# Attention and MLP on one core: later input groups and two tiles' probabilities turned through DRAM, and TensorE's batches written out

## Chip, core and metric

The kernel runs on one core of one Trainium2 chip. The metric is the device time of one execution in microseconds (us); lower is better. TensorE is called PE, VectorE DVE, ScalarE ACT, GpSimd POOL, and SyncE, which issues most DMAs, SP.

## What is computed

Four sequences (B = 4) of S = 2048 rows, D = 512, in fp32:

```
xn = layernorm(x) * gamma + beta
q, k, v = xn @ Wq, xn @ Wk, xn @ Wv          # one head, 512 wide
a  = softmax(causal(q @ k.T / sqrt(512))) @ v @ Wo
x1 = layernorm(x + (a + x))
h  = silu(silu(x1 @ w1.T) @ w3.T) @ w2.T
out[e] += gate * h                            # top 2 of 8 experts: the index e is a row of the output, 0 to 7
y  = layernorm(x1 + out)
```

The mixture's results land in the first eight rows only, so the second stage computes h for all rows and adds it, gated, into eight of them.

## The kernel before, in words

Every product is made of three fp32r products (`split_product`, lines 348 to 353): operands are split into a rounded part `_hi` and the rest `_lo`, and hi*hi, lo*hi and hi*lo are added in PSUM. So each operand needs a rounding copy (mostly on ACT) and a subtraction (on DVE) before PE may read it. The weights are folded first: M = Wq Wk^T and Wvo = Wv Wo, so that g = xn M takes the place of q (scores are g xn^T) and v already holds the output projection.

A batch has 16 tiles of 128 rows in 4 groups of 4. x must be had turned (features on partitions, `xt_hi`, `xt_lo`, 2048 columns). x comes in pairs of tiles into one buffer `xin` (loaded by ACT's queue); DVE takes statistics, POOL forms scale and shift (`norm_x`), ACT normalises in place. PE turns a pair in two units of four 128x128 transposes (`turn_x`, line 1250; four units a group), ACT applies gamma and beta from PSUM into `affine`, DVE rounds and subtracts (`split_x`). Units 0 and 1 of group g+1 are made in the first tile of group g, units 2 and 3 in its third.

In `tile(b, t)` PE makes the scores of tile t+1 (one chunk per group of keys, up to four), turns the probabilities of tile t chunk by chunk (`turn_probs`, line 1319) and adds them times v (`attend`). After the third tile of a group come the projections of the next one (called the window here): v of its first tile, g, and v of the other three. Probabilities of tiles 8 to 14 (`FAR`, line 71) don't go over PE: SP stores them to DRAM and loads them back with 32x32 blocks moved (four loads per chunk, in runs of 32 elements), and DVE turns the blocks (`STREAM_TRANSPOSE`, line 942).

Behind the attention, `residual` (DVE) adds the doubled x row block in `tok` (four slots, loaded by SP), and `norm_behind` makes both layernorms one tile apart: ACT's first normalisation of tile t gives x1, which SP stores (`store_x1`), the second one of tile t-1 writes over the same slot once that store has landed, and SP stores the output (`store_out`).

The order of the work is written out by hand: each engine's program is a list in program order, with waits on counting semaphores. Each engine runs batches in a hardware loop (`Fori`) whose body begins at tile 7 (`PEELED`); tiles 0 to 6 of batch 0 and 7 to 15 of batch 3 stand outside (for SP the body begins at tile 3). SP's list for a tile is: load `tok`, for `FAR` tiles the stores of all chunks and the loads of two, then `store_x1(t-2)`, `store_out(t-3)`, then the other loads. SP waits in order, and so one late item holds all behind it. Stage 2 (the MLP, on PE lines 1430 to 1495) is not touched.

Of the kernel before, what the change touches and what calls it, by code (L numbers as in the profile page):

```python
# [40 lines left out]
def attention_mlp(nc, x, wq_t, wk_t, wv_t, wo, gamma, beta, w1_t, w3_t, w2_t, wr_t, out):  # L41
# [32 lines left out]
    x1_scratch = nc.dram_tensor("x1_scratch", [B * S, D], F32, kind="Internal").ap()  # L74

    with ExitStack() as whole:
# [44 lines left out]
        rinv = sb("rinv", [P, 2], F32, stage01)  # L121
        xt_hi = sb("xt_hi", [P, DC, S], F32R, stage01)
# [46 lines left out]
        x_loaded = [sem(f"x_loaded{i}") for i in range(2)]  # L169
        x_normed = sem("x_normed")  # L170
        x_turned = sem("x_turned")
# [47 lines left out]

        def turn_bank(n):  # L220
            return TURN0 + n % 2
# [4 lines left out]
        for t in range(TILES):  # L226
            if t < GROUP:
                TURNS.append(("v", t))
            if t % GROUP == GROUP - 1 and t + 1 < TILES:
                TURNS += [("v", t + 1 + j) for j in range(GROUP)]  # L230
            if t not in FAR:
                TURNS += [("p", t, c) for c in range(chunks(t))]
# [130 lines left out]

        NEAR_CHUNKS = [(t, c) for t in range(TILES) if t not in FAR for c in range(chunks(t))]
        FAR_CHUNKS = [(t, c) for t in FAR for c in range(chunks(t))]

        def near(b, t, c):
            return b * len(NEAR_CHUNKS) + NEAR_CHUNKS.index((t, c)) + 1

        def far(b, t, c):  # L370
            return b * len(FAR_CHUNKS) + FAR_CHUNKS.index((t, c)) + 1

        def through_dram(b, t, c):

            tiles_with = [u for u in FAR if chunks(u) > c]
            return b * len(tiles_with) + tiles_with.index(t) + 1

        def p_rows(t, c):

            at = (t % 2 * GROUP + c) * P_BLOCK  # L380
            return p_scratch[at:at + P * width(t, c)]

# [10 lines left out]
        def _(sp):  # L393
            for s in start_at_one:
                sp.sem_inc(s, 1)
            weights = [w.rearrange("(c p) n -> p c n", p=P) for w in (wq_t, wk_t, wv_t, wo)]
# [29 lines left out]

            def tile(b, t, before=True, last=False):
# [4 lines left out]
                if t in FAR:  # L432
                    for c in range(chunks(t)):
                        store_p(b, t, c)
                    for c in range(2):
                        load_p(b, t, c)
# [13 lines left out]
                if t in FAR:  # L450
                    for c in range(2, chunks(t)):
                        load_p(b, t, c)

            for t in range(3):
                tile(0, t, before=False)
            with sp.Fori(0, B - 1) as b:
                for t in range(3, TILES):
                    tile(b, t)
                for t in range(3):
                    tile(b + 1, t)  # L460
            for t in range(3, TILES):
# [27 lines left out]
        def _(pool):  # L489
# [26 lines left out]
            def norm_x(b, pair):  # L516
                n = b * PAIRS + pair
# [11 lines left out]
            def tile(b, t, last=False, before=True):  # L529
# [5 lines left out]
                if k == 3 and g + 2 < GROUPS:  # L535
                    norm_x(b, 2 * (g + 2))
                if k == 3 and g + 2 == GROUPS and not last:
                    norm_x(b + 1, 0)
# [8 lines left out]
                if t == TILES - 1 and not last:  # L547
                    norm_x(b + 1, 2)
                if k == 0 and g + 1 < GROUPS:
                    norm_x(b, 2 * (g + 1) + 1)  # L550
# [8 lines left out]
            for pair in range(FIRST_PAIRS):  # L559
                norm_x(0, pair)  # L560
# [40 lines left out]
        def _(act):  # L601
# [12 lines left out]
            def load_x(b, pair):  # L614
                for slot in range(2):
                    act.dma_start(xin[:, slot, :], x[bass.ds(b * S + (2 * pair + slot) * P, P), :]).then_inc(x_loaded[slot], DMA)

            def turn_x(b, g, u, more=True):

                n = g * XUNITS + u  # L620
                act.wait_ge(xt_ready, 1 + b * (GROUPS * XUNITS) + n)
                act.wait_ge(x_turned, b * (GROUPS * XUNITS) + n + 1)
# [5 lines left out]
                if u % 2 == 1 and more:  # L628

                    if n // 2 + 1 < TILES // 2:  # L630
                        load_x(b, n // 2 + 1)
                    else:
                        load_x(b + 1, 0)
# [9 lines left out]
            def norm_x(b, pair):  # L643
                act.wait_ge(x_shift, b * PAIRS + pair + 1)
                normalise(2, xin[:, 0, :], xin[:, 0, :])
                normalise(3, xin[:, 1, :], xin[:, 1, :]).then_inc(x_normed, 1)
# [18 lines left out]
            def wait_turned(b, t, c):  # L665
                if t in FAR:
# [23 lines left out]
            def turn_probs(b, t, c):  # L690
# [4 lines left out]
                turned_ = pt_f[:, n % 2, 0:w] if t in FAR else psum[:, turn_bank(turn_use(t, c)), 0:w]  # L695
# [13 lines left out]
            def tile(b, t, last=False, before=True):  # L709
# [7 lines left out]
                if chunks(t) > 1:  # L717
                    turn_probs(b, t, 1)
                if more and k == 0:
                    turn_x(b, g + 1, 1)  # L720
                if more and k == 2:
                    turn_x(b, g + 1, 2)
# [8 lines left out]
                if more and k == 1:  # L731
                    norm_x(b, 2 * (g + 1) + 1)
                for c in range(max(chunks(t), n_next)):
                    if c >= 2 and c < chunks(t):
                        turn_probs(b, t, c)
                    if more and k == 2 and c == chunks(t) - 1:
                        turn_x(b, g + 1, 3, more=not (last and g + 2 == GROUPS))
# [6 lines left out]
                    if c == 1 and t == TILES - 2 and not last:  # L744
                        turn_x(b + 1, 0, 1)
                    if c == 1 and t == TILES - 1 and not last:
                        turn_x(b + 1, 0, 3)
                    if c == 2 and t == TILES - 1 and not last:
                        project_g(b + 1, 0)
                if t == TILES - 2:  # L750
                    turn_probs(b, TILES - 1, 0)
                if k == 3 and g + 2 < GROUPS:
                    norm_x(b, 2 * (g + 2))
                if k == 3 and g + 2 == GROUPS and not last:
                    norm_x(b + 1, 0)
# [4 lines left out]
                if more and k == 2:  # L760
                    project_v(b, GROUP * (g + 1))
                    project_g(b, g + 1)
                    for j in range(1, GROUP):
                        project_v(b, GROUP * (g + 1) + j)
                if t == TILES - 1 and not last:
                    exp_first(b)
                    norm_x(b + 1, 2)
# [22 lines left out]
            load_x(0, 0)  # L790
            weights_to_hi(0, range(1))
            norm_x(0, 0)
            weights_to_hi(0, range(1, 2))
            act.wait_ge(affine_loaded, 2 * DMA)
            turn_x(0, 0, 0)
            weights_to_hi(0, range(2, 3))
            turn_x(0, 0, 1)
# [3 lines left out]
            norm_x(0, 1)  # L801
            turn_x(0, 0, 2)
            turn_x(0, 0, 3)
# [3 lines left out]
            norm_x(0, 2)  # L807
# [55 lines left out]
        def _(dve):  # L863
# [40 lines left out]
            def norm_x(b, pair):  # L904
                for s in range(2):
                    dve.wait_ge(x_loaded[s], b * (TILES // 2 * DMA) + (pair + 1) * DMA)
                statistics(lambda s: xin[:, s - 2, :], 2, 4, x_variance)
# [22 lines left out]
            def split_probs(b, t, c):  # L930
                n, w = BEFORE[t] + c, width(t, c)
                dve.wait_ge(pt_hi_ready, b * CHUNKS + n + 1)
                turned_ = pt_f[:, n % 2, 0:w] if t in FAR else psum[:, turn_bank(turn_use(t, c)), 0:w]
# [49 lines left out]
            def tile(b, t, last=False, before=True):  # L983
# [7 lines left out]
                if t in FAR:  # L991
# [3 lines left out]
                if t != TILES - 1:  # L995
                    split_probs(b, t, 0)
                if t in FAR:
                    turn_probs(b, t, 1)
                if more and k == 0:
# [4 lines left out]
                if chunks(t) > 1:  # L1004
                    split_probs(b, t, 1)
                if more and k == 0:
                    split_x(b, g + 1, 1)
                if more and k == 2:
# [11 lines left out]
                if t in FAR:  # L1020
                    for c in range(2, chunks(t)):
                        turn_probs(b, t, c)
                        split_probs(b, t, c)
                if k == 3 and g + 2 < GROUPS:
                    norm_x(b, 2 * (g + 2))
                if k == 3 and g + 2 == GROUPS and not last:
                    norm_x(b + 1, 0)
# [8 lines left out]
                if t == TILES - 1 and not last:  # L1036
                    split_x(b + 1, 0, 3)
                if t == TILES - 1 and not last:
                    norm_behind(b, t - 1)
                if chunks(t) > 2 and t not in FAR:  # L1040
# [5 lines left out]
                if t == TILES - 1 and not last:  # L1046
                    split_g(b + 1, 0)
                if chunks(t) > 3 and t not in FAR:
                    split_probs(b, t, 3)
                if t == TILES - 2:  # L1050
                    split_probs(b, TILES - 1, 0)
                if t == TILES - 1 and last:
                    turn_x1(0, 2)
                    turn_x1(0, 3)
                    split_wr()
                if more and k == 2:
# [5 lines left out]
                if more and k == 0:  # L1062
                    norm_x(b, 2 * (g + 1) + 1)
# [3 lines left out]
            def batch(b, last):  # L1067
# [10 lines left out]
                else:  # L1078
                    row_bias(b + 1, 0)
                    norm_x(b + 1, 2)  # L1080
# [21 lines left out]
            norm_x(0, 0)  # L1102
# [6 lines left out]
            norm_x(0, 1)  # L1109
# [7 lines left out]
            norm_x(0, 2)  # L1117
# [119 lines left out]
        def _(pe):  # L1237
# [13 lines left out]
            def turn_x(b, g, u):  # L1251

                n = g * XUNITS + u
                if u % 2 == 0:
                    pe.wait_ge(x_normed, b * (TILES // 2) + n // 2 + 1)
# [63 lines left out]
            def turn_probs(b, t, c):  # L1319
                if t in FAR:  # L1320
# [24 lines left out]
            def tile(b, t, last=False, before=True):  # L1345
# [8 lines left out]
                if t != TILES - 1:  # L1354
                    turn_probs(b, t, 0)
                if more and k == 0:
                    turn_x(b, g + 1, 0)
                if t + 1 < TILES:
                    score(b, t + 1, chunks(t + 1) - 1)
                if more and k == 0:  # L1360
                    turn_x(b, g + 1, 1)
                if more and k == 2:
                    turn_x(b, g + 1, 2)
# [4 lines left out]
                for c in range(chunks(t)):  # L1368
# [6 lines left out]
                    if more and k == 2 and c == chunks(t) - 1:  # L1375
# [150 lines left out]
```

## Time and profile before

| | us |
|---|---|
| device time, median of 3 runs | 1636.32 (1636.14 to 1638.45) |
| device time of the profiled execution | 1635.72 |
| its span, first to last instruction | 1633.9 |
| PE busy | 1615.7 (99%) |
| DVE busy | 885.7 (54%) |
| ACT busy | 681.0 (42%) |
| POOL busy | 283.8 (17%) |

The share of an engine is its busy time over the span. Matmuls are pipelined and their ends are modelled, so rows of one product show more than the distance to the next start. The granted clock of PE was 1.00 of 2.4 GHz throughout. Attention (four batches) takes about three quarters of the span, stage 2 the rest.

### The profile page before, as it was taken

The numbers are of one execution on the slowest core, as the hardware profiler recorded it, in microseconds if no ns is written. First come the engines' busy times: TensorE is split into PE (matmuls) and PEld (weight loads), VectorE is DVE, ScalarE is ACT, GpSimd is POOL, SyncE is SP. The second block draws the span as 40 slices with busy tenths as digits, with TensorE's granted clock in tenths as the row PEclk, the third lists the DMA queues.
The fourth block names the chain that finished last, engine by engine and source line by source line (L and its number), as shares of the span: only waits on it lengthen the run. The fifth ranks groups of instructions, "written<-read, shape, count | busy, mean of one in ns | idle before, by whom it ended". The sixth has DMA issues, their size and how long they took to land.

```text
span 1633.9 us, 23601 instructions
## 1 busy us (share of the span) xinstructions
PE 1615.7 (99%) x7591; PEld 1335.6 (82%) x7591; DVE 885.7 (54%) x2296; ACT 681.0 (42%) x1301; POOL 283.8 (17%) x491
## 2 busy tenths in 40 slices
PE   9999999999999999999999999999999999999998
PEld 7888888888888888888888888888878888888886
DVE  5564645565364555455455545545565656556563
ACT  5443433353343344343333434343344444444442
POOL 1120201121120112121101212010131221212211
PEclk9999999999999999999999999999999999999999
DMA  4111625321154432123535123253664313223100
GB/s 161 59 61 52 155 76 139 100 94 56 60 136 104 113 94 95 54 91 107 134 85 123 61 76 104 78 138 97 157 133 63 51 26 51 37 40 51 26 0 8
DMA packets 365766, 136.64 MB, mean 84 GB/s; under 512 B 317008, under 2 KB 321104, under 8 KB 365664
## 3 DMA queue, kind: packets, MB, share of 16 engines
q1 hardware_dynamic: 354768, 116.48, 28.5%
q10 hardware_dynamic: 10896, 18.90, 3.6%
q8 instruction: 53, 0.87, 0.2%
q14 instruction: 49, 0.40, 0.1%
HBM read 79.73 MB, written 55.59 MB: 83 GB/s over the span
## 4 chain that ended last, share of the span: by engine, by line
PE 80%; issue 10%; DVE 4%; ACT 2%; POOL 2%; DMA 1%; ACTq 0%; POOLq 0%; SPq 0%; DVEq 0%
PE psum L351 25%; PE psum L353 25%; PE psum L352 25%; PE psum L1326 1%; PE psum L1262 1%; PE psum L1437 1%; PE psum L1436 1%; POOL rstd L512 1%; PE psum L1445 1%; PE psum L1444 1%; DVE pt_lo L934 1%; ACT affine L625 1%; ACT tok L641 0%; DMA raw<-in_wk_t 0%; DVE xt_hi L915 0%
## 5 line engine op out<-in xcount | busy, mean ns | idle before, releaser
L351 PE MATMUL psum<-xt_hi,g_hi 128*128 128x512 f32 (+3 forms) x640 | 237.5, 371 | 0.4 <-DVE g_lo L923 0.4
L353 PE MATMUL psum<-xt_lo,g_hi 128*128 128x512 f32 (+3 forms) x640 | 229.6, 359 | 0.0
L352 PE MATMUL psum<-xt_hi,g_lo 128*128 128x512 f32 (+3 forms) x640 | 229.3, 358 | 0.0
L351 PE MATMUL psum<-v_hi,pt_hi 128*128 128x512 f32 x544 | 220.8, 406 | 6.2 <-DVE pt_lo L934 3.9
L353 PE MATMUL psum<-v_lo,pt_hi 128*128 128x512 f32 x544 | 212.8, 391 | 0.0
L352 PE MATMUL psum<-v_hi,pt_lo 128*128 128x512 f32 x544 | 212.7, 391 | 0.0
L509 POOL TENSOR_TENSOR var_eps<-meanvar,eps 128x2 f32<-128x2 f32 (+1 forms) x97 | 18.9, 195 | 1005.4 <-DVE meanvar L901 1004.3
L946 DVE TENSOR_REDUCE rowmax<-psum 128x1 f32<-128x512 f32 (+3 forms) x160 | 97.1, 608 | 149.1 <-PE psum L353 147.7
L820 ACT ACTIVATE act_f<-psum 128x512 f32<-128x512 f32 x128 | 76.7, 599 | 199.7 <-PE psum L353 199.1
L641 ACT ACTIVATE tok<-tok,shift,rstd 128x512 f32<-128x512 f32 x128 | 97.5, 809 | 104.1 <-POOL shift L514 103.8
L590 POOL TENSOR_TENSOR expo<-euler,shifted 128x32 f32<-128x32 f32 x16 | 86.9, 5429 | 282.1 <-DVE shifted L1163 282.1
L696 ACT ACTIVATE pt_hi<-pt_f 128x512 fp32r<-128x512 f32 (+2 forms) x96 | 55.4, 578 | 191.0 <-DVE pt_f L942 190.4
L351 PEld LDWEIGHTS psum<-xt_hi,g_hi 128*128 128x128 f32 x640 | 121.1, 189 | 17.1 <-issue 0.7
L352 PEld LDWEIGHTS psum<-xt_hi,g_lo 128*128 128x128 f32 x640 | 120.7, 189 | 15.9
L353 PEld LDWEIGHTS psum<-xt_lo,g_hi 128*128 128x128 f32 x640 | 120.3, 188 | 15.9
L351 PEld LDWEIGHTS psum<-v_hi,pt_hi 128*128 128x128 f32 x544 | 102.2, 188 | 34.6 <-DVE pt_lo L934 11.3
L353 PEld LDWEIGHTS psum<-v_lo,pt_hi 128*128 128x128 f32 x544 | 102.2, 188 | 22.6
L352 PEld LDWEIGHTS psum<-v_hi,pt_lo 128*128 128x128 f32 x544 | 102.4, 188 | 18.3
L679 ACT ACTIVATE probs<-psum,bias 128x512 f32<-128x512 f32 (+3 forms) x157 | 97.1, 623 | 28.5 <-DVE bias L953 12.4
L927 DVE TENSOR_TENSOR v_lo<-psum,v_hi 128x512 fp32r<-128x512 f32 x64 | 44.1, 689 | 119.5 <-ACT v_hi L663 119.5
L923 DVE TENSOR_TENSOR g_lo<-psum,g_hi 128x512 fp32r<-128x512 f32 x64 | 44.3, 692 | 118.7 <-ACT g_hi L638 118.7
L351 PE MATMUL psum<-wvo_hi,h_hi 128*128 128x512 f32 x256 | 101.7, 397 | 2.0 <-DVE h_lo L1153 2.0
(149 smaller groups left out, 3400.6 us busy)
## 6 DMA issues: line engine op xcount, KB each, us to landing
xin<-in_x ACTq DMA_DIRECT2D x64, 256.0 KB, 2.8
tok<-in_x SPq DMA_DIRECT2D x64, 256.0 KB, 2.7
x_scratch<-tok SPq DMA_DIRECT2D x64, 256.0 KB, 2.2
out_dram<-tok SPq DMA_DIRECT2D x64, 256.0 KB, 2.3
p_scratch<-probs SPq DMA_DIRECT2D x64, 256.0 KB, 2.0
probs<-p_scratch SPq DMA_DIRECT2D x256, 64.0 KB, 2.5
x_in<-x_scratch SPq DMA_DIRECT2D x64, 256.0 KB, 4.3
p_scratch<-probs SPq DMA_DIRECT2D x16, 192.0 KB, 1.9
```

The source lines that it names most:

```text
L351: pe.matmul(o, ws, ms, start=first, stop=False, skip_group_check=True)
L352: pe.matmul(o, w_lo, ms, start=False, stop=False, skip_group_check=True)
L353: return pe.matmul(o, ws, m_lo_, start=False, stop=last, skip_group_check=True)
L509: pool.tensor_tensor(var_eps[:, a:z], meanvar[:, a:z, 1], eps[:, o], ALU.add).then_inc(rooted, 1)
L590: pool.tensor_tensor(expo[:], euler[:], shifted[:], ALU.pow).then_inc(exp_ready, 1)
L641: return act.activation(o, y, ACT.Identity, bias=shift[:, slot:slot + 1], scale=rstd[:, slot:slot + 1])
L679: act.activation(probs[:, at:at + w], psum[:, c, 0:w], ACT.Exp, bias=bias[:, t % 2:t % 2 + 1], scale=SCALE, accum_out=sums4[:, t % 2, c:c ...
L696: act.activation(pt_hi[:, n % 2, 0:w], turned_, ACT.Copy).then_inc(pt_hi_ready, 1)
L820: act.activation(act_f[:, n % 2, :], psum[:, bank, :], ACT.Silu)
L923: dve.tensor_tensor(g_lo[:, j, :], psum[:, j, :], g_hi[:, j, :], ALU.subtract).then_inc(g_ready, 1)
L927: dve.tensor_tensor(v_lo[:, tile, :], psum[:, turn_bank(v_use(tile)), :], v_hi[:, tile, :], ALU.subtract).then_inc(v_ready, 1)
L946: return dve.tensor_reduce((rowmax if chunks(t) == 1 else rowmax4)[:, c:c + 1], psum[:, c, 0:width(t, c)], AX.X, ALU.max)
```

## The change

- x of groups 1 to 3 (in batch 0 of group 3 alone) is no longer turned on PE. After its normalisation SP stores a pair to DRAM (`xn_scratch`, one store of 512 KB), later loads a group back in 16 loads of 64 KB with 32x32 blocks moved (`load_xq`), into the place of `xt_lo`; DVE turns it into the place of `xt_hi` (`turn_xq`), ACT applies gamma and beta back (`affine_x`), DVE rounds and subtracts (`split_xq`). DVE and ACT do this one window ahead: group 2 in tile 2, group 3 in tile 6, group 1 of the next batch in tile 15.
- Pairs come in another order (`ORDER`), the normalisations stand at other places of the lists (`pair_at`), and SP loads most pairs instead of ACT.
- Probabilities of tiles 3 and 7 go through DRAM too, and DVE turns them inside the window before their tile (`IN_WINDOW`).
- PE's loop over batches becomes a Python loop, so its instructions are written out three times; the other engines keep theirs. SP's loop body now begins at tile 7.

The diff, cut to its core. What all engines share:

```diff
-    FAR = range(2 * GROUP, TILES - 1)
+    FAR = [(t, c) for t in range(TILES) for c in range(chunks(t)) if (t in (GROUP - 1, 2 * GROUP - 1) or 2 * GROUP <= t < TILES - 1)]
...
+        IN_WINDOW = (GROUP - 1, 2 * GROUP - 1)
...
+        EARLY = (6, 7)
+        FIRST_ORDER = (0, 1, 2, 3, 6, 7, 4, 5)
+        ORDER = (2, 3, 4, 0, 1, 5, 6, 7)
+        FIRST_PE_GROUPS = 3
+        def in_dram(first, g):
+            return g >= (FIRST_PE_GROUPS if first else 1)
...
+        def load_pair(engine, b, pair):
+            for slot in range(2):
+                engine.dma_start(xin[:, slot, :], x[bass.ds(b * S + (2 * pair + slot) * P, P), :]).then_inc(x_loaded[slot], DMA)
+        def pair_at(b, t, first, last):
+            if first:
+                pair = {0: 3, 1: 6, 2: 7, 3: 4, 4: 5}.get(t)
+                return None if pair is None else (b, pair, True)
+            if t < PEELED:
+                pair = {1: 6, 3: 7}.get(t)
+                return None if pair is None else (b, pair, False)
+            pair = {7: 2, 9: 3, 10: 4, 12: 0}.get(t)
+            return None if pair is None or last else (b + 1, pair, False)
```

SP's new helpers:

```diff
+            def store_xn(b, pair, first=False):
+                sp.wait_ge(x_normed, normed_before(b, pair, first) + 1)
+                sp.dma_start(pair_rows(xn_scratch, b, pair), x_pair(pair, first)).then_inc(xn_stored, DMA)
+            def next_pair(b, pair, behind):
+                sp.wait_ge(xn_stored, stored_with(b, behind) * DMA)
+                load_pair(sp, b, pair)
+            def load_xq(b, g, parts=range(DC)):
+                rows_of = xn_scratch[bass.ds(b * S + g * (GROUP * P), GROUP * P), :].rearrange("(t j) (c q i) -> q j c t i", j=LANES, q=QUADRANTS, i=LANES)
+                for c in parts:
+                    for q in range(QUADRANTS):
+                        sp.dma_start(xt_b[q * LANES:(q + 1) * LANES, c, columns(g)].rearrange("j (t i) -> j t i", i=LANES),
+                                     rows_of[q][:, c]).then_inc(xq_loaded[g], DMA)
```

SP's `tile`, behind the load of `tok`:

```diff
+                if t < PEELED and before:
+                    if t == 0:
+                        store_xn(b, 5)
+                        next_pair(b, 6, behind=5)
+                        load_xq(b, 2, range(2))
+                    if t == 1:
+                        load_xq(b, 2, range(2, DC))
+                    if t == 3:
+                        next_pair(b, 7, behind=6)
+                    if t == 5:
+                        store_xn(b, 7)
...
+                if t >= PEELED and not last:
+                    if t == 7:
+                        load_pair(sp, b + 1, 2)
+                    if t == 12:
+                        store_xn(b + 1, 4)
+                    if t == TILES - 1:
+                        sp.wait_ge(scores_ready, b * CHUNKS + CHUNKS)
+                        load_xq(b + 1, 1)
```

SP's `tile`, at its end:

```diff
+                if t == 2 and before:
+                    store_xn(b, 6)
+                if t == 5:
+                    sp.wait_ge(xn_stored, stored_with(b, 7) * DMA)
+                    load_xq(b, 3)
...
+                if not last:
+                    if t == 8:
+                        store_xn(b + 1, 2)
+                    if t == 9:
+                        next_pair(b + 1, 3, behind=2)
+                    if t == 11:
+                        store_xn(b + 1, 3)
+                        next_pair(b + 1, 4, behind=3)
+                    if t == 12:
+                        next_pair(b + 1, 0, behind=4)
```

DVE's new transpose:

```diff
+            def turn_xq(b, g, c):
+                dve.wait_ge(xq_loaded[g], (b + 1 if g == GROUPS - 1 else b) * (DC * LOADS))
+                dve.transpose(xt_a[:, c, columns(g)], xt_b[:, c, columns(g)]).then_inc(xq_turned, 1)
```

DVE's `tile`, the window (ACT's has the same order):

```diff
                 if more and k == 2:
-                    split_x(b, g + 1, 3)
                     split_v(b, GROUP * (g + 1))
+                    if slot and at_projection(t, not before):
+                        norm_x(*slot)
+                    if g + 2 < GROUPS and in_dram(not before, g + 2):
+                        for part in range(DC):
+                            turn_xq(b, g + 2, part)
+                        for part in range(DC):
+                            split_xq(b, g + 2, part)
                     split_g(b, g + 1)
-                    for j in range(1, GROUP):
+                    window = range(chunks(t + 1)) if t + 1 in IN_WINDOW else ()
+                    for c in window:
+                        turn_probs(b, t + 1, c)
+                    split_v(b, GROUP * (g + 1) + 1)
+                    for c in window:
+                        split_probs(b, t + 1, c)
+                    for j in range(2, GROUP):
                         split_v(b, GROUP * (g + 1) + j)
```

PE's `tile` and its loop:

```diff
-                if t != TILES - 1:
+                if t != TILES - 1 and t not in IN_WINDOW:
                     turn_probs(b, t, 0)
-                if more and k == 0:
-                    turn_x(b, g + 1, 0)
+                on_pe = not before and not in_dram(True, g + 1)
+                if on_pe and k == 0:
+                    turn_x(b, g + 1, 0, first=True)
...
-            with pe.Fori(0, B - 1) as b:
+            for b in range(B - 1):
                 batch(b, False)
```

## Rows read from the trace of the kernel before

**Rows 1.** Page: busy time of PE and its weight loads, share of the span

```profile
PE 1615.7 (99%) x7591; PEld 1335.6 (82%) x7591; DVE 885.7 (54%) x2296; ACT 681.0 (42%) x1301; POOL 283.8 (17%) x491
```

**Rows 2.** Groups by line, PE's transposes: xcount | busy us, mean ns | idle before

```profile
L1262 PE MATMUL psum<-ident,xin 128*128 128x128 f32 x256 | 38.6, 273 | 1.5 <-ACT affine L625 1.0
L1326 PE MATMUL psum<-ident,probs 128*128 128x128 f32 x208 | 33.2, 273 | 0.5 <-ACT probs L679 0.5
```

**Rows 3.** Timeline, PE: start us, us, what, count; four transposes and what follows

```profile
331.55 0.60 PE L1326 MATMUL psum<-ident,probs 128*128 128x128 f32 x4
331.90 0.49 PE L351 MATMUL psum<-v_hi,pt_hi 128*128 128x512 f32 x1
332.23 0.39 PE L352 MATMUL psum<-v_hi,pt_lo 128*128 128x512 f32 x1
332.46 0.39 PE L353 MATMUL psum<-v_lo,pt_hi 128*128 128x512 f32 x1
```

**Rows 4.** Timeline, PE in tiles 4 and 8 of batch 1: idle time in brackets

```profile
401.37 0.50 PE L351 MATMUL psum<-v_hi,pt_hi 128*128 128x512 f32 x1 [0.39 <-DVE pt_lo L934]
...
472.49 0.50 PE L351 MATMUL psum<-v_hi,pt_hi 128*128 128x512 f32 x1 [0.23 <-DVE pt_lo L934]
```

**Rows 5.** Line 1262 alone: what ended PE's idle time (us, times)

```profile
  ACT xin L641: 1.6, 4
```

**Rows 6.** Windows: stretch, us, busy (x) by engine, clock, DMA share, GB/s

```profile
400.58:471.87 71.29, 70.90 (x349) 59.14 (x347) 37.33 (x93) 29.79 (x60) 12.17 (x28) 1.00 0.30 92
...
988.20:1059.29 71.09, 70.69 (x349) 59.22 (x347) 37.44 (x93) 29.65 (x60) 12.13 (x28) 1.00 0.29 91
```

**Rows 7.** Timeline, DVE: pair statistics, the loop's branch, tile 10's window

```profile
336.82 1.29 DVE L897 BATCH_NORM_STATS2 stats<-xin 128x6 f32<-128x512 f32 x2
...
450.83 0.75 DVE L965 SCALAR_TENSOR_TENSOR tok<-psum,rinv,tok 128x512 f32<-128x512 f32 x1 [2.85 <-issue]
...
508.82 0.69 DVE L927 TENSOR_TENSOR v_lo<-psum,v_hi 128x512 fp32r<-128x512 f32 x1 [3.19 <-ACT v_hi L663]
515.62 0.69 DVE L923 TENSOR_TENSOR g_lo<-psum,g_hi 128x512 fp32r<-128x512 f32 x1 [6.11 <-ACT g_hi L638]
```

**Rows 8.** Groups by line and form, DVE: block transposes and casts

```profile
L942 DVE STREAM_TRANSPOSE pt_f<-probs 128x512 f32<-128x512 f32 x64 | 45.1, 705 | 9.0 <-PE psum L353 9.0
...
L915 DVE CAST xt_hi<-affine 128x512 fp32r<-128x512 f32 x64 | 28.6, 447 | 24.0 <-ACT affine L625 23.7
```

**Rows 9.** Timeline, SP: DMA issues of tile 11, batch 1, and of stage 2

```profile
499.21 6.43 SPq L408 DMA_DIRECT2D p_scratch<-probs  x3
505.78 5.36 SPq L416 DMA_DIRECT2D probs<-p_scratch  x8
...
512.33 2.65 SPq L416 DMA_DIRECT2D probs<-p_scratch  x4
...
1246.63 4.99 SPq L361 DMA_DIRECT2D x_in<-x_scratch  x4
```

**Rows 10.** Page: DMA issues, xcount, KB each, median us to landing

```profile
xin<-in_x ACTq DMA_DIRECT2D x64, 256.0 KB, 2.8
...
x_scratch<-tok SPq DMA_DIRECT2D x64, 256.0 KB, 2.2
...
x_in<-x_scratch SPq DMA_DIRECT2D x64, 256.0 KB, 4.3
```

**Rows 11.** Timeline, ACT at the start of batch 1

```profile
339.90 1.52 ACT L641 ACTIVATE xin<-xin,shift,rstd 128x512 f32<-128x512 f32 x2 [2.60 <-POOL shift L514]
...
350.64 1.52 ACT L641 ACTIVATE tok<-tok,shift,rstd 128x512 f32<-128x512 f32 x2 [1.99 <-POOL shift L514]
352.07 0.36 ACT L696 ACTIVATE pt_hi<-psum 128x256 fp32r<-128x256 f32 x1
```

**Rows 12.** Timeline, SP at the start of batch 1

```profile
347.49 0.33 SPq L421 DMA_DIRECT2D x_scratch<-tok  x1
```

**Rows 13.** Timeline, PE: first product of tile 1's attention, batch 1

```profile
353.03 0.47 PE L351 MATMUL psum<-v_hi,pt_hi 128*128 128x512 f32 x1
```

More of the change, by code:

```diff
@@ L534, in tile @@
                 pool.tensor_tensor(y, y, y, ALU.add).then_inc(res_doubled, 1)
[L535 to L538, printed above, removed]
+                slot = pair_at(b, t, not before, last)
+                if slot and at_middle(t, not before):
+                    norm_x(*slot)
                 if t == TILES - 2 and not last:
@@ L559, in _ @@
             for pair in range(FIRST_PAIRS):
-                norm_x(0, pair)
+                norm_x(0, pair, first=True)
             for t in range(PEELED):
@@ L612, in fold_to_hi, with turn_x @@
                     act.activation((m_hi, wvo_hi)[pair][:, n % DC, :], psum[:, fold_bank(n), :], ACT.Copy).then_inc(fold_hi, 1)
[L614 to L622, printed above, removed]
+            def turn_x(b, g, u, first=False, then_load=None):
+                act.wait_ge(xt_ready, 1 + b * (GROUPS * XUNITS) + g * XUNITS + u)
+                act.wait_ge(x_turned, turned_before(b, g, u, first) + 1)
                 for k in range(2):
@@ L627, in turn_x, with affine_x @@
                 last.then_inc(affine_ready, 1)
[L628 to L633, printed above, removed]
+                if then_load is not None:
+                    load_pair(act, b, then_load)
+            def affine_x(b, g, c):
+                act.wait_ge(xq_turned, dram_groups_before(b, g) * DC + c + 1)
+                act.activation(xt_b[:, c, columns(g)], xt_a[:, c, columns(g)],
+                               ACT.Identity, bias=beta_sb[:, c:c + 1], scale=gamma_sb[:, c:c + 1]).then_inc(affine_ready, 1)
             def project_g(b, g):
@@ L730, in tile @@
                     norm_behind(b, t - 2)
-                if more and k == 1:
-                    norm_x(b, 2 * (g + 1) + 1)
+                slot = pair_at(b, t - 1, not before, last) if t else None
+                if slot and at_end(t - 1, not before):
+                    norm_x(*slot)
                 for c in range(max(chunks(t), n_next)):
@@ L735, in tile @@
                         turn_probs(b, t, c)
-                    if more and k == 2 and c == chunks(t) - 1:
-                        turn_x(b, g + 1, 3, more=not (last and g + 2 == GROUPS))
+                    if on_pe and k == 2 and c == chunks(t) - 1:
+                        turn_x(b, g + 1, 3, first=True, then_load=2 * (g + 2) if g + 2 < FIRST_PE_GROUPS else None)
                     if c < n_next:
@@ L751, in tile @@
                     turn_probs(b, TILES - 1, 0)
[L752 to L755, printed above, removed]
+                slot = pair_at(b, t, not before, last)
+                if slot and at_middle(t, not before):
+                    norm_x(*slot)
                 if t and t < TILES - 2:
@@ L994, in tile @@
                     chunk_max(b, t + 1, c)
-                if t != TILES - 1:
+                if t != TILES - 1 and t not in IN_WINDOW:
                     split_probs(b, t, 0)
-                if t in FAR:
+                if (t, 1) in FAR and t not in IN_WINDOW:
                     turn_probs(b, t, 1)
-                if more and k == 0:
+                on_pe = not before and not in_dram(True, g + 1)
+                slot = pair_at(b, t, not before, last)
+                if on_pe and k == 0:
                     split_x(b, g + 1, 0)
@@ L1036, in tile @@
                 if t == TILES - 1 and not last:
+                    for part in range(DC):
+                        turn_xq(b + 1, 1, part)
                     split_x(b + 1, 0, 3)
```

254 lines of the change are left out of this document (169 added, 85 removed).

## Prediction

> **What bounds the kernel now.** I read the page's busy line first: TensorE (PE) works 99% of the span and no other engine reaches 55% [rows 1]. So I looked for PE work that can go and for waits that could come. PE's own waits are few and short, so the work comes first: the groups by line show what the diff takes from PE, out of 256 transposes of x and 208 of probabilities [rows 2]. Their printed means (273 ns) overlap one another, so I priced them from start to start in PE's timeline: four transposes begin at 331.55, the next product at 331.90, the one after it at 332.23, while products otherwise start 0.23 us apart. A group of four thus costs 0.35 plus the 0.10 that the next start is late, 0.45 us; over all such groups I count a median of 0.44 [rows 3]. Last I read SP's queue, because the change puts most of its new work there.
>
> The sum is made against the profiled execution (span 1633.9, device time 1635.7 us); the median of the runs shown is 0.6 us above it.
>
> **What goes.** Of 64 x groups of four, 24 stay (12 in batch 0, 4 in each later batch) and 40 go; of the probabilities, tile 3 (one group) and tile 7 (two) go in each batch, 12 groups. 52 x 0.44 = 22.9 us, all of it on PE's path.
>
> Two kinds of stalls go with them. Where a moved x unit sat ahead of a split on VectorE (DVE), PE idled 0.39 us in tile 4 (three batches) and 0.23 in tile 8 (four); by starts these are 0.56 and 0.39, so 2.1 to 3.2, I take 2.7 [rows 4]. PE also waited for the normalised x in front of a transpose, 1.6 us in four places, of which three go: 1.0 [rows 5]. After these nothing seems late next at those places: the splits that PE then wants stand first on DVE, though in tile 8 by a margin of a tenth only.
>
> The loop: the stretch from tile 4 to tile 8 takes 71.29 us with PE's branch back in it and 71.09 without [rows 6]. Two branches: 0.4 us. PE's instructions are else the same. DVE's own branch back shows as 2.85 us of idle time with "issue" as its end, and DVE's loop stays [rows 7]. The Trainium skill (Runtime: NRT & Kernel Launch, Instruction fetch mechanics) says that a taken branch breaks the sequential prefetch and stalls until the target page has come. By that rule, at DVE's price, PE would gain 5.7 us in place of 0.4 (1623.8 in the end); PE's rows decide for 0.4.
>
> Gain in all: 22.9 + 2.7 + 1.0 + 0.4 = 27.0 us.
>
> **What is added beside other work.** A group of x that comes from DRAM costs DVE four transposes more (0.705 each); the casts and subtractions, 4 x (0.45 + 0.69), were there already, as were ScalarE's (ACT) affines [rows 7, 8]. They sit in the projections' window (96 products, about 22 us of PE). By tile 10's window, which began at 505.3, DVE is free from 4.2 us after the start until the first g part comes at 10.3 [rows 7]; tile 6's is alike. Four transposes end at 6.8, the splits at 11.2; the four g splits then run back to back and end at 15.1, as before. Tile 7's two transposes and the split of the next v follow until 18.4, and PE needs that v's bank at 19.0: covered by 0.6. If that cover is gone the cost is what DVE is late, once a window. For the group that is turned at a batch's end the burst of 16 loads holds SP for 10.7 us (0.67 each, [rows 9]) from the last score of the batch on, some 5 us ahead of DVE's request; the splits end just before the next row maximum. I take 0 for both; the bounds are 0 and 0.6 us a window.
>
> **What is added on the path: SP's queue.** SP runs in order and each 64 KB load of 128-byte runs holds it 0.67 us (eight in 5.36) [rows 9]. Sixteen are issued for each x group, and two places put ACT or DVE behind SP.
>
> (a) Tile 10's window, batches 0 to 2. DVE, GpSimd (POOL) and ACT now normalise x pair 4 inside it, ahead of the g splits. SP loads that pair only at the end of its tile 11, behind the third store of tile 11's probabilities (near 505.3 in batch 1), 12 loads, two stores, the store of pair 3 and its landing. In before's clock: that third store comes about 3.4 us sooner (an estimate: ACT's exponent no longer waits for two affine units of 1.0 us each and for the second one's transposes); the last of the 12 loads ends at 514.98 - 3.4 = 511.6 [rows 9]. Pair 3's store 0.4, landing 2.2 for half its size [rows 10], I take 2.5: 514.5. Two loads 0.9, landing 2.8 [rows 10]: 518. From there statistics to ACT's start take 3.1 us (336.82 to 339.90), two normalisations 1.5 [rows 7, 11]: 522.6. Behind them on ACT stand four g copies (0.5 apart) and the copy of v 13, then DVE's split 0.7: 526.0. PE wants that bank for v 15: the window's first projection ended 0.8 ahead of its split at 508.82 [rows 7], so at 508.0; 0.9 earlier for two x units, and 72 products of 0.227 on, that is 523.5. The wait is 2.5 us; bounds 0 (pair there in time) and 5 (nothing comes sooner). Three times: 7.5 us.
>
> (b) Start of batches 1 to 3. Pair 5 is normalised at 341.4 [rows 11]; only then SP stores it (0.4, landing 2.7), loads pair 6 (0.9) and issues eight loads for group 2 (5.4): 350.8. Behind those stands the store of tile 14's x1, until now at 347.49 [rows 12]. It lands at 353.2, and ACT's second normalisation of the pair at 350.64 needs that, since it writes over the same rows [rows 11]. Then 0.7, the copy 0.4, the split 0.4 and hand-overs of 0.2: PE starts tile 1's attention at 354.9. Before it started at 353.03 [rows 13]; without tile 0's two x units it wants 352.1. Wait: 2.8. The second eight loads hold SP from 353.9 to 359.3, tile 15's x1 lands at 361.7, and by the same steps tile 2's attention starts at 363.6 where PE (354.9 + 1.4 + 0.3 + 3.0 + 2.7) wants 362.3: 1.3. Together 4.1, bounds 0 and 7.5 (a landing of 4.3 [rows 10] for each of the two stores). Three times: 12.3 us.
>
> I take both middles because every step has its own row nearby. Later in a batch SP is late too, but what it brings there is asked for several us afterwards. Nothing is taken off the last batch's tail.
>
> Net: 27.0 - 7.5 - 12.3 = 7.2 us. Profiled 1628.5; median 1636.3 - 7.2 = 1629.1.
>
> **The rivals.** *SP is not in the way.* The later stage's loads, four times the size, are issued at 4.99 us for four [rows 9], a third as long per run. If an x load's issue takes half of 0.67, the first eight end at 348.1, x1 lands before ACT wants it and (b) falls to about 0.3; with (a) as it stands 27.0 - 7.5 - 0.9 = 18.6, so 1617.7; with (a) gone too 1610. Against it: the probabilities' loads have the x loads' shape and size, and all take 0.67.
>
> *Slower: the landings grow.* One mechanism, SP's round trips through DRAM behind bursts of 128-byte runs. The later stage's 256 KB loads in such runs land after 4.3 us, x in long runs after 2.8, a plain store after 2.2 [rows 10]. If the two x1 stores of (b) and the pair load of (a) each take 2 us more than I gave them, that is 6 us a batch, 18 in all: 1647; at the 1.5 us between 4.3 and 2.8 it is 13.5: 1642.6. It decides from 2.4 us a batch, where the gain is used up. For it: bursts of 8 to 16 loads now stand where x's own stores and loads run. Against it: today's x1 stores follow eight such loads in tiles 8 to 13, and PE waits for nothing there. The Trainium skill (DMA: Bandwidth & Descriptors, Specifications) wants runs of at least 512 bytes for line rate, below which an engine reads, modifies and writes; the rows on landings go its way, the rows on the tiles do not.
>
> *No change:* PE's transposes go but the two waits eat them whole, (a) at 4 and (b) at 5. That is inside my bounds: 1636.
>
> **How the numbers follow.** The forecast with its two waits, a net of 4 to 13 us (own range 1623 to 1633): 0.5. SP not in the way: 0.2 (1609 to 1622). No change: 0.12. Slower by growing landings or a third wait of that kind: 0.18, half of it under 1641. A measurement of this kernel tells some 0.2% (3.3 us) from nothing, so faster means under 1633.0 and slower over 1639.6; with the forecast's upper edge spilling into the middle, faster is 0.66, same 0.14, slower 0.20. The range 1611 to 1641 leaves out the best end of one rival and the upper half of the other.
>
> **What would show each step.** Transposes of x: 96, of probabilities: 160; PE's busy time 20 to 25 us less. In tile 10's window of the first three batches PE idles 2 to 3 us before its last v projection, with DVE's v split named as releaser, and DVE's statistics wait for x's landing. At the start of batches 1 to 3 PE idles before tile 1's and tile 2's attention, released by the split of the turned probabilities, and ACT stands at its second normalisation. Wrong: no idle time at those two places (then near 1610), waits of PE for x parts or g in the windows of tiles 2 and 6, which I price at nothing, or an idle PE behind its unrolled code.

## The result and the profile after

| kernel | time, median (us) | runs | ratio to before, 95% interval |
|---|---|---|---|
| before | 1636.43 (1635.68 to 1638.48) | 8 | |
| after | 1638.74 (1635.38 to 1643.97) | 8 | 1.002 (1.0011 to 1.003) |

The change makes the kernel 0.1 to 0.3% slower. 1629.1 was forecast. 1638.7 lies inside the range of 1611 to 1641, but the sign is wrong. The runs after also spread over 8.6 us where those before spread over 2.8. The profiled run after is the fastest of its eight: 1635.4 us, against 1635.7 in the profiled run before.

The work has gone, as the page's busy line and the two groups of transposes show; they answer to [rows 1, 2].

```profile
PE 1597.9 (98%) x7383; PEld 1319.8 (81%) x7383; DVE 913.7 (56%) x2348; ACT 670.0 (41%) x1261; POOL 280.8 (17%) x491
```

```profile
L1516 PE MATMUL psum<-ident,probs 128*128 128x128 f32 x160 | 26.6, 277 | 0.0
L1452 PE MATMUL psum<-ident,xin 128*128 128x128 f32 x96 | 14.5, 273 | 0.9 <-ACT affine L757 0.9
```

PE is 17.8 us less busy and has 208 instructions fewer, yet the span is only 0.4 us shorter (1633.5). I had forecast 20 to 25 us less busy time; what is missing is products that took longer (6.4 us, below). So I look at what PE waits for. This is the view of waits of the kernel after: what waited for what, us in all, times, the longest.

```profile
PE psum L361 <- DVE v_lo L1091: 11.9, 3, 4.4
PE psum L361 <- DVE pt_lo L1098: 9.6, 8, 2.4
PE psum L1594 <- POOL mask_bf L636: 2.3, 1, 2.3
PE psum L361 <- DVE h_lo L1343: 2.0, 2, 1.5
```

The first row is place (a), the last v projection of tile 10's window in batches 0 to 2. The second is mostly place (b), the start of batches 1 to 3. By starts, (a) costs 4.47, 4.59 and 3.29 us, 12.35 in all; (b) costs 2.30, 2.58 and 2.09 ahead of tile 1's attention and 1.09, 0.35 and 0 ahead of tile 2's, 8.4 in all. Together they are 20.75 us.

That still leaves a gain. What takes the rest stands in PE's timeline behind the wait (start, us, instruction, idle time in brackets) and in the windows around it (stretch, us, busy time of PE, its weight loads, DVE, ACT and POOL, PE's granted clock, DMA share, GB/s).

```profile
522.60 0.39 PE L362 MATMUL psum<-wvo_hi,xt_lo 128*128 128x512 f32 x1
522.82 0.39 PE L363 MATMUL psum<-wvo_lo,xt_hi 128*128 128x512 f32 x1
527.64 0.80 PE L361 MATMUL psum<-wvo_hi,xt_hi 128*128 128x512 f32 x1 [4.43 <-DVE v_lo L1091]
528.24 0.63 PE L362 MATMUL psum<-wvo_hi,xt_lo 128*128 128x512 f32 x1
528.66 0.63 PE L363 MATMUL psum<-wvo_lo,xt_hi 128*128 128x512 f32 x1
529.09 0.63 PE L361 MATMUL psum<-wvo_hi,xt_hi 128*128 128x512 f32 x1
```

```profile
512.00:522.80 10.80, 10.80 (x49) 8.96 (x48) 1.53 (x5) 0.33 (x1) 1.60 (x5) 1.00 0.47 140
522.80:527.60 4.80, 0.41 (x2) 0.00 (x0) 3.10 (x6) 4.10 (x8) 0.63 (x1) 0.96 0.28 109
527.60:531.10 3.50, 3.46 (x9) 2.81 (x10) 0.58 (x1) 0.00 (x0) 0.00 (x0) 0.57 0.00 0
531.10:541.00 9.90, 9.90 (x54) 8.76 (x54) 4.77 (x8) 1.23 (x2) 0.00 (x0) 1.00 0.00 0
```

Ahead of the wait products start 0.227 us apart, behind it 0.427. The granted clock is 1.00 (2.4 GHz), then, after 4.8 us in which PE worked 0.41, it is 0.57: nearly the whole stretch at 1.2 GHz. After that it is 1.00 again. In this run four of the six long waits, two at (a) and two at (b), are followed by such a stretch; 29 products start late in them, by 6.4 us together. The kernel before has no such stretch in its batches. The other runs of the kernel after have more of it: the mean granted clock is 0.996 at 1635.4 us, 0.993 to 0.995 at 1637 to 1643, and 0.991 at 1643.5 and 1644.0. The clock does not order all of them: the run of 1642.9 us has 0.994.

### The profile page after: what moved, and what is told of

It reads as the page before. It is cut to its first block, busy times and chain, and to the rows that moved or that the text cites. A ratio compares the mean times of both kernels' runs of the same rounds, so it can differ in the third digit from the quotient of the medians.

```text
span 1633.5 us, 23758 instructions
## 1 busy us (share of the span) xinstructions
PE 1597.9 (98%) x7383; PEld 1319.8 (81%) x7383; DVE 913.7 (56%) x2348; ACT 670.0 (41%) x1261; POOL 280.8 (17%) x491
## 4 chain that ended last, share of the span: by engine, by line
PE 63%; issue 26%; POOL 4%; DVE 3%; ACT 2%; DMA 1%; SPq 1%; POOLq 0%; ACTq 0%; DVEq 0%
PE psum L361 20%; PE psum L363 19%; PE psum L362 19%; POOL rstd L650 2%; PE psum L1629 1%; PE psum L1630 1%; ACT tok L775 1%; PE psum L1637 1%; PE psum L1638 1%; PE psum L1516 1%; SPq L518 1%; DVE stats L1043 1%; POOL shift L652 1%; DMA beta_sb<-in_beta 0%; POOL var_eps L647 0%
## 5 line engine op out<-in xcount | busy, mean ns | idle before, releaser
L831 ACT ACTIVATE pt_hi<-pt_f 128x512 fp32r<-128x512 f32 (+2 forms) x108 | 62.9, 584 | 219.9 <-DVE pt_f L1106 219.2
L361 PE MATMUL psum<-wvo_hi,xt_hi 128*128 128x512 f32 x256 | 101.5, 397 | 11.9 <-DVE v_lo L1091 11.9
```

The costliest lines, as they stand in the source:

```text
L361: pe.matmul(o, ws, ms, start=first, stop=False, skip_group_check=True)
L831: act.activation(pt_hi[:, n % 2, 0:w], turned_, ACT.Copy).then_inc(pt_hi_ready, 1)
```

## The experiments

My theory (W): the transposes bring the forecast gain; SP's late round trips at (a) and (b) and the fall of PE's clock behind them give it back. Its rivals: the clock has another reason, so that a wait costs its own length only (C); or the gain is lost elsewhere, in VectorE's new work or PE's longer code (U).

| kernel | median (us) | ratio to before, 95% interval | granted clock of the profiled run |
|---|---|---|---|
| after | 1638.74 | 1.0020 (1.0011 to 1.0030) | 0.996 |
| e_a: (a) undone | 1621.83 | 0.9913 (0.9899 to 0.9927) | 0.997 |
| e_b: (b) undone | 1631.14 | 0.9965 (0.9951 to 0.9978) | 0.994 |
| e_ab: both undone | 1611.57 | 0.9846 (0.9832 to 0.9859) | 1.000 |
| e_warm: waits filled with products | 1635.41 | 0.9989 (0.9980 to 0.9998) | 0.998 |
| e_best: both, loads dealt out | 1609.13 | 0.9833 (0.9819 to 0.9846) | 0.998 |
| e_hold: e_ab and a made wait | 1629.20 | 0.9963 (0.9950 to 0.9977) | 0.994 |
| e_hold_warm: that wait filled | 1623.70 | 0.9925 (0.9912 to 0.9939) | 1.000 |
| e_loop: before, PE without a loop | 1636.12 | 1.0001 (0.9992 to 1.0010) | 0.999 |
| e_x_only: e_best, tiles 3 and 7 on PE | 1613.81 | 0.9859 (0.9843 to 0.9876) | 0.999 |

**Place (a) alone.** SP stores pair 3 and loads pair 4 earlier within its tile 11:

```
 at the head of tile 11:    + store_xn(b + 1, 3)
 behind the far stores:     + next_pair(b + 1, 4, behind=3)
 at the end of tile 11:     - store_xn(b + 1, 3); next_pair(b + 1, 4, behind=3)
```

> Place (a) alone is undone: SyncE stores pair 3 ahead of tile 11's probabilities and loads pair 4 behind their stores and ahead of their loads, in place of behind all of it. Theory W (SyncE's late round trips make two waits, and TensorE's granted clock falls after some of them): the waits ahead of the last v projection of tile 10's window go (4.47, 4.59 and 3.29 us in the changed kernel's profile, 12.35 in all), and with them the half-speed stretches that followed two of them (some 1.65 us each, more of them in its slower runs): 1638.7 - 12.4 - 3 to 6 = 1620 to 1623. The waits at the start of batches 1 to 3 (8.4 us) stay. Rival C (waits cost their own length only, the clock falls for another reason, say dense code): 1626, granted clock still about 0.995. Rival U (the unrolled code or VectorE's new work ate the gain elsewhere): under 5 us gained, 1634 or more.

Measured 1621.8, as W has it (1620 to 1623; C had 1626): 16.9 us less, of which the waits explain 12.35. SP's timeline in this version:

```profile
493.68 0.41 SPq L507 DMA_DIRECT2D xn_scratch<-xin  x1
494.19 2.62 SPq L486 DMA_DIRECT2D p_scratch<-probs  x3
497.43 0.88 SPq L435 DMA_DIRECT2D xin<-in_x  x2
```

Pair 3 is stored ahead of the probabilities, and pair 4 is loaded at 497.4, before the window begins at 498.6. PE's three waits are gone, and no slow stretch is left there; two remain at (b).

**Place (b) alone.** SP issues the x1 and output stores first:

```
 tile 0, 1, ahead of the stores:  - load_xq(b, 2, ...)
 tile 0, 1, behind the stores:    + load_xq(b, 2, range(2 * t, 2 * t + 2))
```

> Place (b) alone is undone: in tiles 0 and 1 SyncE issues the x1 and output stores first and the bursts of eight loads for group 2 behind them. Theory W: the waits ahead of tile 1's and tile 2's attention go (6.97 + 1.4 us over three batches) and the half-speed stretches after tile 1's (two in the profiled run): 1638.7 - 8.4 - 3 to 5 = 1625 to 1627. The waits in tile 10's window stay at 3 to 5 us each. Rival C: 1630, clock about 0.995 still. Rival U: under 4 us gained, 1635 or more.

Measured 1631.1 at a clock of 0.994: over W's 1625 to 1627, and nearest to C's 1630 at 0.995. By its time alone this run speaks for C. What PE waited for in it:

```profile
PE psum L361 <- DVE v_lo L1090: 13.1, 3, 5.1
PE psum L361 <- DVE pt_lo L1097: 4.7, 6, 1.3
```

Tile 1's wait is gone, but other waits grew. Tile 2's are 0.76, 1.08 and 0.90 us (2.7 together), those at (a) 5.25, 4.93 and 3.38 (13.6 in place of 12.35), and one of 0.88 is new in batch 0. So PE waits 3.6 us less than in the profiled run of the kernel after, and this profiled run is 2.8 us shorter (1632.6). Behind the three waits at (a) the clock stayed low longer: 30 products start late, by 6.4 us, as much as in the kernel after with both places waiting. So (b) alone does not decide between W and C; the held wait below does.

**Both places.** The two edits together.

> Both places are undone together, the rest of the change stays. Theory W: the whole gain of the transposes comes out and the clock stays at 1.000 as in the kernel before: 1636.4 - 27 = 1609.4, with the small stalls that stayed in tiles 8 and the first group 1609 to 1612. Rival C: 1638.7 - 20.8 = 1618, clock about 0.995. Rival U: 1625 or more, with idle or stretched products of TensorE somewhere else than the two places.

Measured 1611.6: W (C had 1618 at 0.995). The granted clock is 1.000, and no product in the batches starts late for it. U is out: with the two places mended, the unrolled code and VectorE's work in the windows leave the gain whole. PE's waits:

```profile
PE psum L361 <- DVE pt_lo L1098: 4.5, 6, 1.3
```

What is left of (b) is tile 2's attention: 0.50, 1.45 and 1.10 us. Its cause is in GpSimd's timeline:

```profile
353.13 1.04 POOL L672 TENSOR_TENSOR tok<-tok 128x512 f32<-128x512 f32 x1 [6.07 <-DMA tok<-in_x]
```

GpSimd doubles tile 1's residual rows ahead of tile 0's statistics; their load stood behind the first eight loads (issued at 350.03).

**The loads dealt out.** 4, 8 and 4 loads behind the stores of tiles 0, 1 and 2:

```
-                if t < 2 and before:
-                    load_xq(b, 2, range(2 * t, 2 * t + 2))
+                if t < 3 and before:
+                    load_xq(b, 2, (range(1), range(1, 3), range(3, DC))[t])
```

> Both places are undone as in the run before it that undid both, and the burst of loads for group 2 is dealt out as 4, 8 and 4 loads behind the output stores of tiles 0, 1 and 2, so that tile 1's residual rows no longer wait behind eight loads. In that earlier run tile 2's attention still waited 0.50, 1.45 and 1.10 us, with GpSimd's statistics of tile 0 behind the late residual load as the cause. Theory W: these 3.05 us go: 1611.6 - 3 = 1608.6 (1607.5 to 1610), clock 1.000. Rival D (tile 2's wait is set by the landing of tile 15's x1 store, wherever the loads stand): 1611 to 1612.

Measured 1609.1, and PE waits nowhere at the start of batches 1 to 3, so rival D is out as well. The residual load now goes out as soon as its slot is free. The clock of 0.998 has nothing to do with the two places: the trace's slow stretches stand in the first 20 us and in stage 2. This version beats both kernels, by 1.7% and 1.8%.

```profile
345.77 2.38 SPq L518 DMA_DIRECT2D xt_b<-xn_scratch  x4
349.35 0.35 SPq L525 DMA_DIRECT2D tok<-in_x  x1
```

**The clock, first try.** The kernel after, with products into an unused bank ahead of the six long waits:

```
+                if b and t == 1:
+                    filler(b, 2, 9)
...
+                        if t == 10 and j == 3 and not last:
+                            filler(b, 4, 14)
```

> The changed kernel with its waits left as they are, but TensorE multiplies into an unused bank during them: 14 products of 512 columns (3.2 us) ahead of the last v projection of tile 10's window in batches 0 to 2, 9 (2.0 us) ahead of tile 1's attention in batches 1 to 3. Their results are read by nobody. It prices the clock alone. Theory W: the ends of the waits stay where they were, the half-speed stretches go and the granted clock is 1.000 or 0.999: 1628 to 1630, that is 9 to 10 us under the changed kernel's median and 6 to 7 under its fastest run. Rival C: no gain, 1638 to 1640, clock about 0.995 (where a wait is shorter than the filling, up to 2 us more).

Measured 1635.4: neither. None of the six filled waits is followed by a slow stretch, as W has it; a wait of 2.32 us that was not filled, ahead of tile 2 in batch 3, is followed by one. But only 3.3 us came back. The waits themselves did not keep their length. With the filling counted in they are 13.0 at (a), 8.4 ahead of tile 1 and 4.9 ahead of tile 2, 26.3 in place of 20.75. In part that must be so: where PE ran slowly behind tile 1's wait in the kernel after, it came later to tile 2's, which was then 0.35 and 0 us long (batches 2 and 3); at full speed it stood there for 1.28, 1.25 and 2.32 in batches 1 to 3. Why (a) and tile 1's waits grew by 2.1 together is open. So this experiment did not price the clock.

**The clock by itself.** In e_ab, where no transfer is late, VectorE holds PE up at place (a) for a fixed time, without and with 14 products in it:

```
+                    if t == 10 and not last:
+                        for i in range(12):
+                            dve.tensor_reduce(held[:, i:i + 1], wvo_hi[:, 0, :].bitcast(F32), AX.X, ALU.max)
                     split_v(b, GROUP * (g + 1) + 1)
```

> The version with both places undone, plus an artificial wait of known length at place (a): VectorE reduces an unused row 12 times (0.61 us from start to start) ahead of its split of the second v tile in tile 10's window of batches 0 to 2, so that TensorE waits some 4.3 us ahead of the last v projection, as it did in the changed kernel, while no transfer is late. Theory W: 3 x 4.3 of waiting and a stretch of half-speed clock behind each (1.65 us): 1611.6 + 12.9 + 5 = 1629.5, clock 0.997. Rival C (the clock is not the wait's doing): 1624.5 and clock 1.000.

> The same artificial wait, and TensorE multiplies into an unused bank during it (14 products of 0.227 us, 3.2 us, read by nobody). The wait's end is set by VectorE's 12 reductions and so does not move. Theory W: 1611.6 + 12.9 = 1624.5 with the clock at 1.000, 5 us under the run without these products. Rival C: the same time as without them. Rival A (a slow stretch is taken out of the next wait, so that the clock costs nothing in the end): also the same time, though the clock differs; here the next wait is far off, so A expects it only if something behind TensorE is late by itself.

Measured 1629.2 and 1623.7: 5.5 us between the two, where W says 5 and both rivals 0. The wait was 3.85 us in each of the three batches, alike in both (3.18 of filling and 0.68 of rest in the second). The windows around the first one (columns as above), first without, then with the products:

```profile
220.00:227.50 7.50, 7.50 (x34) 6.01 (x32) 5.99 (x10) 1.94 (x4) 0.00 (x0) 1.00 0.19 72
227.50:231.30 3.80, 0.17 (x1) 0.00 (x0) 3.80 (x8) 0.60 (x1) 0.00 (x0) 0.91 0.00 0
231.30:237.40 6.10, 6.04 (x14) 4.80 (x15) 0.60 (x2) 0.52 (x1) 0.00 (x0) 0.50 0.01 3
237.40:245.00 7.60, 7.60 (x40) 6.63 (x39) 3.59 (x6) 0.71 (x2) 0.00 (x0) 1.00 0.00 0
```

```profile
220.00:228.00 8.00, 8.00 (x37) 6.64 (x36) 5.99 (x11) 2.39 (x4) 0.00 (x0) 1.00 0.42 116
228.00:231.90 3.90, 3.67 (x17) 2.70 (x15) 3.90 (x7) 0.60 (x1) 0.00 (x0) 1.00 0.00 0
231.90:238.00 6.10, 5.81 (x26) 4.81 (x27) 2.22 (x5) 0.60 (x1) 0.00 (x0) 1.00 0.01 3
```

In the third stretch of each, the 6.1 us behind the wait, PE gets through 14 products without the filling and through 26 with it. VectorE's hold is the same in both, and DMA moves nothing in this wait. So C falls: the wait's idle time lowers the clock, and the clock costs what comes on top. In the two traces the late products make 7.0 us; 0.6 of it comes back in shorter waits ahead of tile 2, and the filled run reached the first wait 0.8 us later. The rest agrees with the 5.5.

**PE's loop.** The kernel before with one edit: `for b in range(B - 1)` in place of `with pe.Fori(0, B - 1) as b`.

> The kernel before with one edit of the change alone: TensorE's batches are written out in place of its loop. My term: two branches back at 0.2 us each, 0.4 us less: 1636.0. Rival by VectorE's price of a branch back (2.85 us each): 1630.7. Rival U (the longer code costs fetches): 1637 or more.

Measured 1636.12 against 1636.04: no difference. My 0.4 is too small for this interval (1.5 us either way), but 5.7 us at VectorE's price is out, and so is a cost of the longer code over 1.6 us.

**The gain divided.** In e_best, tiles 3 and 7 go back to PE:

```
-    FAR = [... if (t in (GROUP - 1, 2 * GROUP - 1) or 2 * GROUP <= t < TILES - 1)]
+    FAR = [... if 2 * GROUP <= t < TILES - 1]
-        IN_WINDOW = (GROUP - 1, 2 * GROUP - 1)
+        IN_WINDOW = ()
```

> The fastest version so far (both places undone, loads dealt out 4, 8 and 4), but the probabilities of tiles 3 and 7 are turned by TensorE again, as in the kernel before; the later groups of x stay in DRAM. It divides the gain. My term: 12 groups of four transposes x 0.44 = 5.3 us go back, and tile 8's stall of 0.4 with them at most: 1609.1 + 5.3 = 1614.4 (1613 to 1616). Rival U (the round trips of tiles 3 and 7 and VectorE's work in the projections' windows cost about what they save): 1609 to 1611.

Measured 1613.8, 4.7 us above e_best, where 5.3 was expected: their 12 groups bring nearly their price. e_best's own runs spread over 4.4 us (1606.3 to 1610.7), so the two figures are not told apart.

## Why the prediction was wrong, step by step

**The gain: right.** By their starts, the transposes that went had cost 21 to 24 us, depending on how the products beside them are counted; the forecast was 22.9. With the waits mended (e_best) the change saves 26.9 us (1636.04 to 1609.13); the forecast was 27.0. Inside that, two small terms are off. Tile 8's stall fell from 0.39 to 0.31 and did not go: the margin of a tenth that I saw there was none. The loop's 0.4 was not measurable.

**The windows at nothing: right.** PE has no wait of 0.2 us or more for x, g or a split in the windows of tiles 2 and 6, and none at the ends of batches 0 to 2 that was not there before. One of 0.4 is new in tile 14 of the last batch.

**(a), 7.5 us: mis-sized; it is 12.35.** The mechanism is as forecast. SP, DVE and ACT in tile 10's window of batch 1, each a timeline of the kernel after:

```profile
499.45 2.75 SPq L486 DMA_DIRECT2D p_scratch<-probs  x3
502.34 6.45 SPq L494 DMA_DIRECT2D probs<-p_scratch  x8
508.96 0.50 SPq L499 DMA_DIRECT2D x_scratch<-tok  x1
509.57 0.36 SPq L503 DMA_DIRECT2D out_dram<-tok  x1
510.06 2.64 SPq L494 DMA_DIRECT2D probs<-p_scratch  x4
512.87 0.50 SPq L507 DMA_DIRECT2D xn_scratch<-xin  x1
516.15 0.91 SPq L435 DMA_DIRECT2D xin<-in_x  x2
```

```profile
519.39 1.29 DVE L1043 BATCH_NORM_STATS2 stats<-xin 128x6 f32<-128x512 f32 x2 [11.14 <-DMA xin<-in_x]
```

```profile
522.47 1.52 ACT L775 ACTIVATE xin<-xin,shift,rstd 128x512 f32<-128x512 f32 x2 [14.95 <-POOL shift L652]
```

The third store is over at 502.2, 3.4 us sooner than in [rows 9], as estimated. The eight loads then took 6.45 in place of 5.36 (one of them held SP for 1.76), so the twelfth ended at 512.7 where I had 511.6. Pair 3's store landed after 3.10 us, not 2.5. From pair 4's landing to ACT's start it took the 3.1 us of the forecast. So PE waited 4.6 us, not 2.5; 4.5 in batch 0 and 3.3 in batch 2. All three lie inside the bound of 5.

**(b), 12.3 us: mis-sized the other way; it is 8.4.** The steps in batch 1, on SP, ACT and PE:

```profile
345.46 0.38 SPq L507 DMA_DIRECT2D xn_scratch<-xin  x1
348.37 0.91 SPq L435 DMA_DIRECT2D xin<-in_x  x2
349.38 4.48 SPq L518 DMA_DIRECT2D xt_b<-xn_scratch  x8
354.06 0.37 SPq L499 DMA_DIRECT2D x_scratch<-tok  x1
```

```profile
356.44 0.81 ACT L775 ACTIVATE tok<-tok,shift,rstd 128x512 f32<-128x512 f32 x1 [3.05 <-DMA x_scratch<-tok]
```

```profile
358.13 0.47 PE L361 MATMUL psum<-v_hi,pt_hi 128*128 128x512 f32 x1 [2.14 <-DVE pt_lo L1098]
```

The whole start lies some 3.9 us later than in [rows 11 to 13], which comes from batch 0: its (a) with the slow stretch cost 6.1, more than it had gained. From pair 5's normalisation to the last of the eight loads it is 8.6 us, forecast 9.4: a load of x holds SP 0.56 us, not the 0.67 of [rows 9] (and not half of it, as the rival "SP is not in the way" had; the "third as long per run" that it starts from is nearly half by the same rows, 1.25 us for 256 KB against 0.67 for 64 KB). So tile 1 waits 2.3, not 2.8. Tile 2 waits 1.1 where 1.3 was forecast, and little or nothing in the two batches in which PE's clock was low on the way to it.

**What failed: the clock is in no term.** The two waits are 20.75 us together, 1 us from my 19.8, and that is luck: (a) came out 4.9 us above its term, (b) 3.9 below. The step that failed is the net, 27.0 - 7.5 - 12.3: it takes a wait as idle time and nothing else, and puts what PE's clock does behind it at nothing. In the profiled run: 26.9 - 20.75 - 6.4 = -0.25, so no gain, against a measured 0.3 (1635.7 to 1635.4). The median lies 3.4 above that, in runs whose granted clock is lower. Of these runs there is no trace: that their rest is more or longer slow stretches is read from the clock alone, and longer waits may have a part in it.

The rival "No change" named about the time of the profiled run, 1636, but by waits of 27 us that eat the gain whole; the waits were 20.75, and the clock took the rest. The condition "It decides from 2.4 us a batch" in the rival by growing landings failed in the same way as the net: landings grew little (3.1 for 2.5), and with 6.4 us for the clock in the sum some 0.3 us a batch would have decided. The Trainium skill (TensorE: Matmul & The Clock Gate, HAM oscillation — how this bites in real kernels) tells of a kernel whose waits for transfers make the array start again at half its clock each time, and counts half of the throttled time as lost. This case's rows agree on the loss: where products start 0.427 us apart in place of 0.227, 47% of the stretch is lost. They differ on "each time": here four of six waits were followed by such a stretch.

## What to carry to other kernels

Price a new wait of the bounding engine twice: its length, and what the clock takes behind it. Here 1.8 us came on top of each held wait of 3.85 us, nearly half of it again, and a change that trades 27 us of work for 20 us of waits in six places gained nothing. A late wait can be mended by order alone: the same DMAs, with the stores that others wait for ahead of the bursts that nobody wants yet, turned 1638.7 into 1609.1. And filling a wait with idle products gave back more where the next thing was not late too (5.5 us in e_hold_warm, 3.3 in e_warm).

## What the hardware showed that I had not expected

- PE's granted clock fell from 2.4 to 1.2 GHz behind single waits of 2.1 to 4.6 us in a stream that was otherwise dense, but not behind each: in the profiled run not behind 2.30 at 355.8 nor behind 3.29 at 819. The same wait of 3.85 us was followed by a short slow stretch in one batch of e_hold and by longer ones in the two others (34 products late in all, by 7.0 us). Even 1.65 us can do: stage 2 has a wait of that length in all 11 traces, and a slow stretch follows it in four (e_warm, e_best, e_loop, e_x_only). What decides whether one follows is open.
- Loads of the same size and run length held SP unequally: 0.56 us each for x (4.48 for eight) and 0.67 for probabilities, with one of 1.76 us in the window of batch 1.
- VectorE shows 2.85 us of idle time at its loop's branch back [rows 7]; taking PE's out changed nothing that 11 runs could tell (1636.12 against 1636.04).
